# Reordering the first loads and splitting x by row tile in the prologue of a cross-attention and FFN kernel

**Profiler page.** One profiled execution on the slowest core, in us unless ns is written; L12 is line 12 of the kernel. 1 busy time (PEld: TensorE's weight loads), 2 busy tenths in 40 slices (PEclk: granted clock), 3 DMA queues, 4 the chain that ended last, 5 costly groups with the idle time before them and its releaser, 6 DMA issues.

```text
span 127.7 us, 2628 instructions; the slowest of 8 cores (125.0 to 127.7 us)
## 1 busy us (share of the span) xinstructions
PE 120.0 (94%) x966; PEld 102.8 (80%) x966; DVE 81.6 (64%) x203; ACT 66.8 (52%) x151; POOL 31.1 (24%) x61
## 2 busy tenths in 40 slices
PE   6979999999999999999997898999999889999990
PEld 6959999999999999999864475878873557778880
DVE  0400037498999989746179998655647998673542
ACT  3022563634775369335052869956258674955420
POOL 0350000000002007710058952110105677010100
PEclk9999988888988888999999999999999999999999
DMA  3799988799894219620000000000000000000000
GB/s 77 119 247 284 337 244 251 179 311 237 282 302 66 57 31 361 151 37 6 3 0 0 3 0 0 5 0 0 5 0 0 3 0 5 0 0 0 5 0 26
DMA packets 16660, 11.60 MB, mean 91 GB/s; under 512 B 5176, under 2 KB 15240, under 8 KB 16648
## 3 DMA queue, kind: packets, MB, share of 16 engines
q1 hardware_dynamic: 16216, 11.37, 32.9%
q10 hardware_dynamic: 432, 0.07, 0.3%
HBM read 11.35 MB, written 0.08 MB: 89 GB/s over the span
## 4 chain that ended last, share of the span: by engine, by line
PE 73%; DVE 10%; ACT 5%; DMA 5%; issue 4%; SPq 1%; DVEq 0%; ACTq 0%
PE psum L615 20%; PE psum L649 20%; DMA w<-in_L_xattn_Wq_dram 5%; PE psum L843 4%; PE psum L584 4%; PE psum L814 3%; PE psum L757 2%; PE psum L802 2%; PE psum L783 2%; PE psum L856 2%; ACT prob L988 2%; DVE far L1283 1%; PE psum L747 1%; PE psum L696 1%; DVE far L1249 1%
## 5 line engine op out<-in xcount | busy, mean ns | idle before, releaser
L615 PE MATMUL psum<-q_sb,near 128*128 128x128 f32 x204 | 26.0, 293 | 0.0
L615 PEld LDWEIGHTS psum<-q_sb,near 128*128 128x128 f32 x204 | 25.6, 209 | 0.0
L584 PE MATMUL psum<-idle 128*128 128x128 f32 x96 | 17.2, 322 | 1.0 <-DVE idle L1142 1.0
L584 PEld LDWEIGHTS psum<-idle 128*128 128x128 f32 x96 | 15.4, 232 | 3.1 <-issue 1.8
L649 PE MATMUL psum<-far,near 128*128 128x129 f32 x102 | 14.1, 308 | 0.0
L649 PEld LDWEIGHTS psum<-far,near 128*128 128x128 f32 x102 | 13.9, 223 | 0.0
L649 PE MATMUL psum<-far 128*128 128x129 f32 x102 | 12.0, 276 | 0.0
L649 PEld LDWEIGHTS psum<-far 128*128 128x128 f32 x102 | 11.8, 194 | 0.0
L910 ACT COPY near<-psum 128x1024 f32<-128x1024 f32 x6 | 6.1, 1012 | 7.3 <-PE psum L615 7.3
L1118 POOL TENSOR_TENSOR far<-far,minus_half 128x4 f32<-128x4 f32 x8 | 8.5, 1068 | 4.8 <-DVE far L1252 2.4
L917 ACT ACTIVATE near<-near 128x1024 f32<-128x1024 f32 (+1 forms) x7 | 6.9, 983 | 5.2 <-DVE near L1198 5.2
(11 more groups left out here) (193 smaller groups left out, 213.3 us busy)
## 6 DMA issues: line engine op xcount, KB each, us to landing
far<-in_ctx_dram SPq DMA_DIRECT2D x5, 640.0 KB, 10.4
near<-in_ctx_keys_dram SPq DMA_DIRECT2D x5, 512.0 KB, 11.7
wqkv_sb<-in_L_ffn_wqkv_dram SPq DMA_DIRECT2D x1, 1536.0 KB, 10.9
w_sb<-in_L_ffn_w_dram SPq DMA_DIRECT2D x1, 682.0 KB
near<-in_ctx_keys_dram SPq DMA_DIRECT2D x2, 256.0 KB, 7.8
wo_sb<-in_L_ffn_wo_dram SPq DMA_DIRECT2D x1, 512.0 KB, 7.5
rotl<-in_rot_tab_dram SPq DMA_DIRECT2D x2, 128.0 KB, 4.5
w_sb<-in_L_ffn_w_dram SPq DMA_DIRECT2D x4, 64.0 KB
```

What stands on the lines that cost most here:

```text
L584: pe.matmul(into[:, 0:P], idle[:, :], idle[:, :], start=True, stop=True)
L615: m = pe.matmul(psum[:, 2 * (i % 2) + s // 4, s % 4 * P:(s % 4 + 1) * P], keyT[:, tile * P:(tile + 1) * P], q_sb[:, j * P:(j + 1) * P], st ...
```

**Timings so far.**

| | before |
|---|---|
| median of 3 runs | 129.43 us (128.43 to 131.15) |
| profiled execution, its time | 129.52 us |
| its span, slowest core | 127.7 us (cores: 125.0 to 127.7) |
| TensorE matmul busy | 120.0 us, 94% |
| VectorE, ScalarE, GpSimd busy | 81.6, 66.8, 31.1 us |

**Computes.**

```python
def attention(k, v, q, Wk, Wv, bv, Wq, bq, Wo, bo):      # k = v = ctx (6404 x 128)
    kp, vp, qp = k @ Wk.T, v @ Wv.T + bv, q @ Wq.T + bq
    probs = softmax(qp @ kp.T / sqrt(128))
    return (probs @ vp) @ Wo.T + bo

x = x + attention(ctx, ctx, layernorm(x), Wk, Wv, bv, Wq, bq, Wo, bo)   # x is 1024 x 128
x = x + ffn(layernorm(x))     # two layers of local attention and gated FFN
```

**Change tried.** Wq becomes the first load of ScalarE's queue, in front of the identity and of bq; bv goes to SyncE's queue behind the keys. The statistics, the power, the normalising, the transposes, their copies, the product with `wqk` and the addition of the bias go row tile by row tile, each with a semaphore count of its own and with its own PSUM bank (6, 3 and 7, 2). `bqk` is copied before the transposed x. The scores of row tile 1 wait for its q alone. The fillers become 8, 2, 2 and 2.

```diff
-BUSY_FIRST = [13, 0, 2, 4]
+BUSY_FIRST = [8, 2, 2, 2]
@@ sync
             sp.dma_start(w4[:, 1, :], Wk).then_inc(ld_w, 16)
-            sp.dma_start(w4[:, 0, :], Wq).then_inc(ld_w, 16)
             for i, load in enumerate(key_loads):
...
+            sp.dma_start(bvc[:, :], bv.rearrange("(p a) -> p a", a=1)).then_inc(ld_bv, 16)
             sp.dma_start(w4[:, 3, :], Wo).then_inc(ld_wvo, 16)
@@ tensor
-            pe.wait_ge(xn_ready, 1)
             for t in range(NT):
-                m = pe.transpose(psum[:, 6, t * P:(t + 1) * P], y_sb[0][:, t, :], ident)
-            m.then_inc(x_turned, 1)
+                pe.wait_ge(xn_ready, t + 1)
+                pe.transpose(psum[:, 6 - 3 * t, 0:P], y_sb[0][:, t, :], ident).then_inc(x_turned, 1)
             keep_busy(BUSY_FIRST[2], psum[:, 5, :])
             pe.wait_ge(pre_act, 1)
-            pe.wait_ge(x_moved, 1)
-            pe.matmul(psum[:, 7, 0:NT * P], wqk, qT[:, :], start=True, stop=True).then_inc(q_made, 1)
+            for t in range(NT):
+                pe.wait_ge(x_moved, t + 1)
+                pe.matmul(psum[:, 7 - 5 * t, 0:P], wqk, qT[:, t * P:(t + 1) * P], start=True, stop=True).then_inc(q_made, 1)
             keep_busy(BUSY_FIRST[3], psum[:, 5, :])
             pe.wait_ge(q_ready, 1)
@@ c_score
+                if j and c == 0:
+                    pe.wait_ge(q_ready, 2)
@@ scalar
+            act.dma_start(w4[:, 0, :], Wq).then_inc(ld_w, 16)
+            act.dma_start(ident, mats[:, 0, :]).then_inc(ld_m, 16)
             act.dma_start(bqc[:, :], bq.rearrange("(p a) -> p a", a=1)).then_inc(ld_bq, 16)
-            act.dma_start(ident, mats[:, 0, :]).then_inc(ld_m, 16)
-            act.dma_start(bvc[:, :], bv.rearrange("(p a) -> p a", a=1)).then_inc(ld_bv, 16)
 
             act.wait_ge(pre_pe, 1)
             act.copy(wqk, psum[:, 4, 0:D]).then_inc(pre_act, 1)
-            act.wait_ge(x_turned, 1)
-            act.copy(qT[:, :], psum[:, 6, 0:NT * P]).then_inc(x_moved, 1)
             act.wait_ge(pre_pe, 2)
             act.copy(bqk, psum[:, 0, 0:1]).then_inc(pre_act, 1)
+            for t in range(NT):
+                act.wait_ge(x_turned, t + 1)
+                act.copy(qT[:, t * P:(t + 1) * P], psum[:, 6 - 3 * t, 0:P]).then_inc(x_moved, 1)
             act.wait_ge(pre_act, 2)
-            act.wait_ge(q_made, 1)
-            act.activation(q_sb[:, :], psum[:, 7, 0:NT * P], ACT.Identity, bias=bqk).then_inc(q_ready, 1)
+            for t in range(NT):
+                act.wait_ge(q_made, t + 1)
+                act.activation(q_sb[:, t * P:(t + 1) * P], psum[:, 7 - 5 * t, 0:P], ACT.Identity, bias=bqk).then_inc(q_ready, 1)
@@ gpsimd
-            powers(0, slice(0, NT))
-            pool.wait_ge(rstd_ready, 1)
+            for t in range(NT):
+                powers(t, slice(t, t + 1))
+            pool.wait_ge(rstd_ready, NT)
@@ vector
-            norm_stats(slice(0, NT))
-            dve.wait_ge(rstd_ready, 1)
             for t in range(NT):
-                m = normalise(t)
-            m.then_inc(xn_ready, 1)
+                norm_stats(slice(t, t + 1))
+            for t in range(NT):
+                dve.wait_ge(rstd_ready, t + 1)
+                normalise(t).then_inc(xn_ready, 1)
```

More of the change, by code:

```diff
@@ L1099, in c_pow @@
             def c_pow(j, b):
-                powers(1 + j, slice(j, j + 1))
+                powers(NT + j, slice(j, j + 1))
             def sin_k(g):
@@ L1216, in c_norm @@
             def c_norm(j, b):
-                dve.wait_ge(rstd_ready, j + 2)
+                dve.wait_ge(rstd_ready, NT + j + 1)
                 normalise(j).then_inc(y0_ready, 1)
```

**Forecast.** Wq's arrival at 7.62 us and the chain to the first score were taken as the bound; first score near 9.5 instead of 10.4, less 0.1 to 0.3 us for keys, left 0.6: 129.43 - 0.6 = 128.8 us, between 127.6 and 130.6.

**Effect.** New time over old: 1.042, so slower.

| | before | after |
|---|---|---|
| median | 130.29 us (128.43 to 134.86, 4 runs) | 134.66 us (133.32 to 134.87, 4 runs) |
| ratio, 95% interval | | 1.042, 1.029 to 1.056: slower |
| profiled execution, its time | 129.52 us | 134.87 us |
| its spans by core | 125.0 to 127.7 us | 125.3 to 133.0 us |

What follows compares the result with a forecast made beforehand.

Steps and rivals of the forecast that it cites:

- That Wq would leave the path: Ahead of the first score: Wq, issued first, lands early, so the 0.49 us of the weight product leave the path.
- I take the same for bq: it lands at about 7.7: At the bias product: bq, third on ScalarE's queue, takes 6.0 us like bv before and lands at about 7.7 us.
- The split: From transposes to q: halved copy, product and activation save about 0.6 us; the bias copy, now ahead, gives back 0.2.
- The way to the other side: TensorE idle from about 5.2 to 7.7 us, some 12 scores at lower clock cost 2.6 us: 131.1 us; slower by over 2%: 0.09.
- The keys as the next bound: At the scores: first keys, landed at 9.6, issued 0.45 us earlier, just allow 9.5; next tiles' keys may cost 0.1 to 0.3 us.

**Why the prediction was wrong.**

The forecast was 128.8 us, a gain of 0.6; measured were 134.7 against 130.3 us, a loss of 4.2% (2.9% to 5.6%).

**The main cause is the late landing of bq, 512 bytes, in the new order of the loads.** The product of Wk and bq (the bias product) waits for it, and everything behind it on TensorE waits too. With the order of the loads changed alone the kernel took 131.4 us beside 126.8 (ratio 1.039). With the row-by-row prologue alone it cost nothing on a typical core (median span of comparable cores 135.8 beside 136.1 us). With bq put in front of Wq in the changed kernel, 2.8 of the 3.3 us that a typical core had lost came back, though only 1.6 to 3.3 us of the 4.3 to 4.5 us of the slowest core.

**That Wq would leave the path: right.** Issued first on ScalarE's queue it landed 2.2 to 2.9 us after issue, and the wait in front of the scores is no longer for it.

**"I take the same for bq: it lands at about 7.7": this is the step that failed.** The prediction saw rightly that bq, now third on its queue, would gate the bias product, which stands ahead of the transposes on TensorE. It sized the term by the 6.0 us that bv had taken from issue to landing in that place in the old order. In the profiled execution of the changed kernel bq took 4.5 to 8.4 us. In five profiled kernels whose ScalarE queue has Wq and the identity ahead of bq, and the keys third on the other queue, it took 4.4 to 9.7 us, median 6.75, over 40 cores. In three kernels with Wq third on SyncE's queue as before, Wq took 3.3 to 6.9, median 3.9, over 24 cores. With eight cores and a time that is that of the slowest, what counts is the late end of that range: bq at 10.06 us on core 2, the slowest, not 7.7. The bias product there started at 10.1 instead of 7.0 us, 3.1 us lost where 0.5 were to be gained. It wasn't a matter of reading too few cores: the row of 6.0 us was that of core 4, already the latest of the eight before. What failed is the carrying over of a landing time from the old order of the loads to the new one.

**The split: a small gain, and smaller than forecast.** Forecast were 0.6 us less 0.2 for the way from the bias product to q. To the first score it takes 2.3 us with the split alone against 2.5 before, and 2.5 with the whole change on a core at full rate. Both have six fillers on that way; that the changed kernel gains nothing because two of them now stand right behind the bias product was not tried apart.

**The way to the other side was the right one, but priced too low and given 9 in 100.** The prediction named it: TensorE idle ahead of bq, then scores at the lower clock, 131.1 us. Both happened on five of eight cores. On core 2, against itself before, the loss of 7.3 us is: 3.1 at the bias product; 1.9 from there to the first score, at 1.2 GHz (4.4 against 2.5 us); 1.5 in the scores (27.3 against 25.8 us); and 0.8 behind them. Of the 1.5 us in the scores about 0.7 is the lower clock (an estimate: they start at 14.5 us and have 0.50 until 16), the rest is that the stretches at 0.81 fell otherwise in the two executions. The prediction counted the lower clock in the scores only and there too high (2.6 us), left it out of the prologue behind the wait, and took the lateness of bq beyond 7.7 us at nothing. How much the clock costs in the prologue, the changed kernel with 14 more fillers in the wait for bq shows: with bq as late as 9.8 us the way to the first score was back at 2.5 us.

**A second way to the lower clock is shown by a core whose bq came early.** Core 1 waited only 0.64 us, with a recorded clock of 1.00, yet its steps ran at half rate up to 9.7 us and it took 4.0 us to the first score, 1.5 more than at full rate. Half rate up to the scores with no fall recorded was seen on nine of 40 cores in kernels with 8 fillers at the head and no others in the wait, and on none of 48 with 13 at the head or 14 more in the wait. The prediction had read from the old fillers that TensorE starts at the lower clock, and named fewer fillers as a risk. What they cost by themselves is open, as no kernel changed the head alone; the loss with the loads alone and all 13 fillers in place, 3.9%, says that they aren't the main cause.

**The keys as the next bound: not reached where it counts.** On core 6, where bq came early, the first score started at 8.7 us, and TensorE ran on without a wait for keys. Cores 4 and 6 won 0.9 and 1.5 us at the first score against themselves before (9.7 to 8.7 on core 6, 10.5 to 9.0 on core 4), and ended 0.2 and 1.6 us earlier. That is the gain the change was able to make; the slowest core hides it.

**Open** is what in the DMA makes the third load late. It isn't the third place alone: with bv, the identity and bq in this order and Wq left where it was, bq took 3.7 to 5.1 us. Nor does it need the 256 KB of keys to be issued in the same moment: with bv issued ahead of them bq still took up to 9.2 us; but on three cores it took 3.7 us or less, so the keys may have a share. And it isn't particular to bq: with bq first, the identity was third behind Wq and took 4.2 to 6.7 us, and held the transposes instead. What is seen is that the third loads of both queues land together, core by core (8.9 and 8.4 us on core 2, 4.7 and 4.6 on core 6). The Trainium skill, "DMA: Bandwidth & Descriptors", section "Issuing engines are not separate DMA queues", warns that issuing from two engines saves only issue time, since both use the same DMA engines; the shared lateness agrees with that, but no run here shows by what it comes about. A kernel that varies the bytes ahead of bq with the number of loads ahead kept wasn't tried.

**What to carry to other kernels.**

A load that a wait hangs on is priced by the order of all early loads on both queues, not by its bytes: 512 bytes cost up to 9.7 us here, and moving one 64 KB load to the head of a queue moved the lateness onto whatever came third. A landing time belongs to the order in which it was measured: the latest of eight cores in the old order, 6.0 us, did not bound the new one. So keep a small load that gates TensorE at the head (bq issued first took 2.3 to 3.3 us on 16 cores), look at what takes the late place instead, and read the landings anew on all cores. And a late load ahead of matmuls is paid twice, once as the wait (3.1 us on the slowest core) and again as the lower clock behind it (1.9 us before the first score), so look at the rate of the matmuls in the stretch after each wait.

**What the runs showed of the hardware.**

- Of 29 waits of 1.57 us or more for a load ahead of the first score, over all profiled cores, 23 came with a granted clock of 0.50 during or after them, five came with matmuls at half rate behind them and a recorded clock of 1.00, and one, of 1.63 us, left it at full rate. Of the shorter waits one, of 1.10 us, came with a fall. In the kernel with the loads moved alone the clock fell, on one core, at over 10 us, more than a microsecond after TensorE had work again behind a wait of 1.57 us.
- The records can call the clock 1.00 while matmuls run at half rate: the first fillers, 128 columns in fp32, took 0.45 us each at a granted 1.00, later ones 0.23. On core 1 of the changed kernel this lasted to 9.7 us, through a wait of 0.64 us.
- In two series many cores were granted 0.81 from 15 to 22 us on to the end, the kernel before included, and its slowest core took 138 us; in a third series the same kernel had mean clocks of 0.98 to 1.00 on all cores and took 126.8. The Trainium skill, "TensorE: Matmul & The Clock Gate", section "Seeing it yourself", names a limiter that takes a whole die to 13/16 of the clock when three of its cores run dense matmuls. The 0.81 agrees; the whole die doesn't: in one execution of the changed kernel with 14 fillers in the wait for bq, cores 2 and 3 had 0.81 from 18 us on while cores 0 and 1 of the same die had 1.00. A difference of 4% is only readable beside its own control.
